# Turning attention probabilities by one VectorE instruction and twelve ScalarE moves, with four weight casts moved to VectorE

## The diff under test

One VectorE instruction transposes each 32x32 square of the whole 128x512 tile within its own 32 partitions into a new buffer `blocks`. Twelve ScalarE copies then move the off-diagonal squares to the partitions where they belong; the four diagonal ones are transposed by VectorE straight into place, as before. TensorE's value product waits for both engines. The high-part casts of the next group's four value-weight tiles leave ScalarE (after quarter 3 of each group) and are done by VectorE (before quarter 4). A buffer of DMA scratch is given a smaller size.

```diff
+        blocks = sb("blocks", [P, HALF])
+        turned_in = blocks[:, :].rearrange("p (j b k) -> p j b k", j=P // SQ, b=HB)
+        pt_b = pt[:, 0, :].rearrange("p (b q) -> p b q", b=HB)
...
                         nc.scalar.copy(vals[:, u, q % GROUP, :], J0[:, :]).then_inc(xv_sb, 1)
+                        act.wait_ge(xb_rdy, c + 1)
+                        for i in range(P // SQ):
+                            for j in range(P // SQ):
+                                if i != j:
+                                    ins = nc.scalar.copy(pt_b[j * SQ:(j + 1) * SQ, :, i * SQ:(i + 1) * SQ],
+                                                         turned_in[i * SQ:(i + 1) * SQ, j, :, :])
+                        ins.then_inc(xp_sb, 1)
...
-            def values_next(g):
-
-                for s in range(GROUP):
-                    pos = G0 + PER_GROUP + SLOT["v"][s]
-                    act.wait_ge(w_ld[slot_of(pos)], 16 * (pos // RING + 1) + PER_GROUP // RING * 16 * g)
-                    nc.scalar.activation(group_item(SLOT["v"][s])[2], ring[:, slot_of(pos), :], ACT.Copy)\
-                        .then_inc(w_hi, 1)
...
                 dve.wait_ge(xs_norm, c + 1)
+                nc.vector.transpose(turned_in, scb.rearrange("p b (j k) -> p j b k", k=SQ)).then_inc(xb_rdy, 1)
                 for i in range(P // SQ):
-                    for j in range(P // SQ):
-                        ins = nc.vector.transpose(
-                            pt[j * SQ:(j + 1) * SQ, 0, :].rearrange("p (b q) -> p b q", b=HB)[:, :, i * SQ:(i + 1) * SQ],
-                            scb[i * SQ:(i + 1) * SQ, :, j * SQ:(j + 1) * SQ])
-                ins.then_inc(xp_sb, 1)
+                    t = slice(i * SQ, (i + 1) * SQ)
+                    ins = nc.vector.transpose(pt_b[t, :, t], scb[t, :, t])
+                ins.then_inc(xp_own, 1)
...
-                    if m != "v":
-                        dve.wait_ge(w_ld[slot_of(pos)], 16 * (pos // RING + 1) + PER_GROUP // RING * 16 * g)
-                        nc.vector.tensor_copy(hi, ring[:, slot_of(pos), :]).then_inc(w_hi, 1)
+                    dve.wait_ge(w_ld[slot_of(pos)], 16 * (pos // RING + 1) + PER_GROUP // RING * 16 * g)
+                    nc.vector.tensor_copy(hi, ring[:, slot_of(pos), :]).then_inc(w_hi, 1)
                     split_lo(pos, base, hi, low, D)
...
+                    pe.wait_ge(xp_own, c)
                     pe.wait_ge(xp_sb, c)
...
-    nc = _bacc.Bacc("TRN2", target_bir_lowering=False, num_devices=1)
+    nc = _bacc.Bacc("TRN2", target_bir_lowering=False, num_devices=1, dynamic_dma_scratch_size=2048)
```

More of the change, by code:

```diff
@@ L187, in decoder_layer @@
             sem("xs_mm"), sem("xs_max"), sem("xs_exp"), sem("xs_rcp"), sem("xs_norm"), sem("bm_rdy"))
+        xb_rdy, xp_own = sem("xb_rdy"), sem("xp_own")
         xt_mm, xp_sb, xpv_mm, xo_hi, xo_lo, xo_mm, xo_add = (
@@ L575, in _ @@
                     first_quarters_split(*FIRST_SPLITS[q])
-                if q == GROUP - 1:
-                    values_next(0)
             with act.Fori(1, GROUPS - 1) as g:
@@ L580, in _ @@
                     quarter(8 * g + q, q, True, True)
-                    if q == GROUP - 1:
-                        values_next(g)
             def atile(b):
```

## The computation

```python
x = _rmsnorm(hidden_states, ln_weight)
h_q = (x @ w_q.T).reshape(b, lq, H, DH)
h_k = (key_value_states @ w_k.T).reshape(b, lk, H, DH)
h_v = (key_value_states @ w_v.T).reshape(b, lk, H, DH)
score = jnp.einsum('bqhd,bkhd->bhqk', h_q, h_k) + position_bias[None]
score = jax.nn.softmax(jnp.where(m, score, -jnp.inf), axis=-1)
attn = jnp.einsum('bhqk,bkhd->bqhd', score, h_v).reshape(b, lq, H * DH)
out = hidden_states + attn @ w_out.T
```

## The kernel as it stood

| what | before |
|---|---|
| median of 3 runs | 1047.91 us |
| profiled execution: time, span | 1047.7 us, 1045.9 us |
| TensorE matmul busy | 1021.5 us (98%) |
| VectorE busy | 781.6 us (75%) |
| ScalarE busy | 394.6 us (38%) |
| sixteen-block turn, all quarters | 960 instructions, 290.6 us, 303 ns each |
| granted TensorE clock, whole span | 0.997 of full |

### Profiler output for the unedited kernel

How to read it: one execution, slowest core, us unless ns; L and a number is a source line. 1 busy time by engine, 2 the same in 40 slices (tenths; PEclk the granted TensorE clock), 3 DMA queues, 4 the chain that set the end, 5 groups by cost and what they waited for, 6 DMA issues and landing times.

```text
span 1045.9 us, 16743 instructions
## 1 busy us (share of the span) xinstructions
PE 1021.5 (98%) x5468; PEld 856.3 (82%) x5468; DVE 781.6 (75%) x2684; ACT 394.6 (38%) x1179; POOL 157.5 (15%) x137
## 2 busy tenths in 40 slices
PE   8998998989999999999999999999999999999998
PEld 7877776778888888888888888888888888888886
DVE  7338788887887688768876887688678858885456
ACT  3137776544333433333333333333333334333331
POOL 2614413422000110000000000000000000000100
PEclk9999999989999999999999999999999999999999
DMA  7101201111120112011101120112012101200002
GB/s 258 61 21 41 62 1 42 41 43 62 59 75 17 46 56 61 10 45 55 60 13 43 55 60 13 43 55 60 13 43 57 58 13 58 59 12 1 2 1 81
DMA packets 33002, 48.42 MB, mean 46 GB/s; under 512 B 5056, under 2 KB 12224, under 8 KB 32960
## 3 DMA queue, kind: packets, MB, share of 16 engines
q1 hardware_dynamic: 30096, 46.67, 14.3%
q10 hardware_dynamic: 2864, 1.22, 0.5%
HBM read 45.78 MB, written 2.10 MB: 46 GB/s over the span
## 4 chain that ended last, share of the span: by engine, by line
PE 91%; DVE 5%; ACT 2%; issue 1%; DMA 0%; SPq 0%; DVEq 0%
PE bank L1019 24%; PE bank L1021 24%; PE bank L1020 24%; PE bank L1240 6%; PE bank L1229 5%; PE bank L1113 2%; PE bank L1152 1%; ACT sc L474 1%; PE bank L1122 1%; PE bank L1289 1%; PE bank L1303 1%; PE bank L1027 1%; DVE pt L880 0%; DVE r_x L661 0%; PE bank L1403 0%
## 5 line engine op out<-in xcount | busy, mean ns | idle before, releaser
L880 DVE STREAM_TRANSPOSE pt<-sc 32x128 f32<-32x128 f32 x960 | 290.6, 303 | 14.3
L311 POOL TENSOR_TENSOR bm<-maskb,pb 128x512 f32<-128x512 bf16 x64 | 75.0, 1171 | 715.6 <-DVE nmx L861 691.4
L524 ACT COPY qt<-bank 128x512 f32<-128x512 f32 x64 | 37.6, 588 | 281.6 <-PE bank L1021 281.6
L545 ACT ACTIVATE sc<-sc,nmx 128x128 f32<-128x128 f32 x256 | 99.8, 391 | 65.2 <-DVE nmx L861 65.2
L852 DVE TENSOR_TENSOR r_o<-bank,r_o 128x512 fp32r<-128x512 f32 x64 | 44.2, 691 | 102.9 <-ACT r_o L536 102.0
L1019 PE MATMUL bank<-r_q,r_c 128*128 128x512 f32 x256 | 105.1, 411 | 0.0
L1019 PE MATMUL bank<-r_x,r_a 128*128 128x512 f32 x256 | 99.8, 390 | 1.5 <-ACT vals L445 0.8
L1019 PE MATMUL bank<-r_q,r_o 128*128 128x512 f32 x256 | 100.7, 393 | 0.0
L1021 PE MATMUL bank<-r_q,r_c 128*128 128x512 f32 x256 | 100.3, 392 | 0.0
L1020 PE MATMUL bank<-r_q,r_c 128*128 128x512 f32 x256 | 100.2, 391 | 0.0
L1019 PE MATMUL bank<-r_c,r_a 128*128 128x512 f32 x256 | 99.9, 390 | 0.0
(11 more groups left out here) (177 smaller groups left out, 1956.7 us busy)
## 6 DMA issues: line engine op xcount, KB each, us to landing
ring<-in_xv SPq DMA_DIRECT2D x32, 256.0 KB, 2.7
ring<-in_xq SPq DMA_DIRECT2D x32, 256.0 KB, 2.9
ring<-in_xk SPq DMA_DIRECT2D x32, 256.0 KB, 2.7
ring<-in_xo SPq DMA_DIRECT2D x32, 256.0 KB, 2.9
ring<-in_ctx_t SPq DMA_DIRECT2D x8, 256.0 KB, 2.8
pb<-in_pos SPq DMA_DIRECT2D x32, 64.0 KB, 2.3
out_x<-acc SPq DMA_DIRECT2D x8, 256.0 KB, 2.0
vals<-in_conv_w SPq DMA_DIRECT2D x2, 768.0 KB, 9.4
```

The costliest lines, as they stand in the source:

```text
L311: nc.gpsimd.tensor_tensor(bm[:, q % 2, :, :], maskb[:, HB * n:HB * n + HB, :], pb[:, h, :].unsqueeze(1).broadcast_to((P, HB, P)), ALU.add)\
L524: nc.scalar.copy(qt[:], J0[:, :]).then_inc(xq_sb, 1)
L545: nc.scalar.activation(t, t, ACT.Exp, scale=-1.0, bias=nmx[:, 0, b:b + 1], accum_out=sums[:, 0, b:b + 1]).then_inc(xs_exp, 1)
L880: ins = nc.vector.transpose(pt[j * SQ:(j + 1) * SQ, 0, :].rearrange("p (b q) -> p b q", b=HB)[:, :, i * SQ:(i + 1) * SQ], scb[i * SQ:(i + ...
```

## Timing with the edit

About level: a run takes 0.36% less time than it did.

The changed kernel takes 1044.72 us (median of 6 runs, 1043.49 to 1045.63) against 1048.22 us for the kernel before (6 runs beside it, 1047.85 to 1049.14): a ratio of 0.9964, 95% interval 0.9951 to 0.9977, or 3.5 us. The execution that was profiled is the slowest of the six, 1045.63 us with a span of 1043.8 us, so the two traces differ by 2.1 us only.

A forecast was written before the change was run, and what follows sets the result against it. The prediction took TensorE to bound the kernel from about 290 us, so only quarter 0's shorter turn would pay: 2.8 us, perhaps 3, giving 1045.0 us, range 1043.5 to 1047.5.

The forecast's parts named there:

- TensorE bounds the rest, so the other 59 quarters gain and lose nothing.: Steady quarters, from about 290 us: value products never wait for the turned probabilities, so the change only uses up slack.
- VectorE saves about 2.9 us a quarter.: The turn on VectorE: twelve of sixteen blocks leave; whole-tile transpose about 0.9 us, four blocks left in place 1.3 us.
- ScalarE's twelve moves take 3.4 us and are off the path.: Steady quarter: twelve moves at 0.28 us each end near 577, about where ScalarE was idle until 577.37.
- the prediction's sum: Quarter 0: statistics end near 212.2, ScalarE's row norms start about 2.7 us earlier; total gain 2.8 us, perhaps 3.
- The wait shrinks from 5.0 to 2.2 us, and part of the slow restart may go.: TensorE's idle time before its turns in quarter 0 falls to about 2.2 us; the slow restart's share got no size.
- The way to the slower side: Strided moves of 0.6 us would end after 580, costing over 1 us in some 59 quarters, about 1115 us; slower 0.11.

## Looking back

### Why the prediction was right

The kernel became 3.5 us faster (1048.22 to 1044.72 us). The main cause of the measured gain is one place: the turn in quarter 0. VectorE's stretch from that turn to the row statistics fell from 5.08 to 1.87 us, and TensorE's wait for the second half of the rows fell with it from 4.99 to 1.78 us. With the new turn in quarter 0 alone the kernel took 1043.46 us against 1047.40 (ratio 0.9964, the same as the whole change, 1044.72 against 1048.22); with the old turn put back there alone it took 1047.71 us, as slow as before.

**TensorE bounds the rest, so the other 59 quarters gain and lose nothing.** Right. With everything of the change but its quarter 0 the ratio was 1.0003 (0.9994 to 1.0012), though VectorE was busy 167 us less over the span there (614.6 us against 781.6). In the steady quarters the value products stand 12.80 us apart before and 12.81 after.

**VectorE saves about 2.9 us a quarter.** Measured 3.21. The whole-tile transpose took 0.71 us, and the next one started 0.63 us behind it, where 0.9 had been estimated; the four in place took 1.21 us, with 1.3 estimated. Sixteen instructions of 128 elements a partition cost 303 ns each, one of 512 elements cost 711 ns. An estimate from these two is (711 - 303)/384 = 1.06 ns an element and about 167 ns of fixed cost in each, which the old turn paid sixteen times and the new one pays five times: eleven of them are 1.84 us. The other large part is that VectorE passes half as many elements a partition, 512 + 4 x 128 = 1024 for 16 x 128 = 2048, since the big transpose uses all 128 partitions and a block only 32: 1.09 us. What is left, 0.28 us, lies between the instructions. The Trainium skill says in "VectorE: DVE Perf Modes", in the section on the errata of SBUF sources, that a large tile pays this fixed latency once and many small tiles pay it each time; these rows agree, as far as the fixed part of the saving goes.

**ScalarE's twelve moves take 3.4 us and are off the path.** They took 3.68 us, 307 ns each and not 280. The prediction let TensorE's wait end by way of ScalarE's row norms, 2.7 us earlier. In quarter 0 the norms did start 2.6 us earlier, counted from the turn (at 213.33, behind ScalarE's own casts and 0.8 us after the statistics); yet VectorE's low parts kept it until 214.38 from centring the rows, and that was what TensorE waited for. So the prediction's sum took the path through ScalarE, while the work that ended the wait was VectorE's own. The first of the norms was done some 0.25 us before VectorE took it up (an estimate: 213.33 + 0.80, the length of a single one), so ScalarE came close to being the limit, and in a steady quarter it has 0.36 us left.

**The wait shrinks from 5.0 to 2.2 us, and part of the slow restart may go.** The wait shrank to 1.78, since all of the 3.21 us saved on VectorE came through. The restart is the term that was left without a price. With spare matmuls that keep TensorE busy while the rows come no earlier, the kernel before took 1045.83 us against 1047.40: TensorE at the lower clock behind its wait costs about 1.6 us. Over the whole span the granted clock had a mean of 0.996 to 0.998 in all 21 executions of the kernel before in that comparison, and of 1.000 in all eleven with the spare matmuls. With the wait at 1.78 us the clock seems to stay up often: a mean of 1.000 in three of six executions of the changed kernel and in three of five with the new turn in quarter 0 alone. Of the latter the three had a median of 1043.15 us, the other two 1044.14 and 1044.60. A mean doesn't tell where the clock fell: in the profiled execution of the changed kernel (0.996) it was also 0.57 from 12 to 16 us, so the count is a hint, and only the profiled executions show the place.

So an estimate of the sum from these numbers is 3.2 us for the wait, 0.8 for a restart saved in half of the executions, less up to 0.34 that the ScalarE moves give back in quarter 2: between 3.7 and 4.0 us, where the medians show 3.5 us with an interval of 2.4 to 5.1. The path to the gain was right. That 1045.0 us came within 0.3 us of the measured 1044.72 is partly luck: the gain was put at 2.8 to 3 us, with a wait reckoned 0.4 us too long and a restart hardly counted, and the kernel before measured 0.3 us slower in these runs (1048.22) than in the three that the prediction started from (1047.91).

**The way to the slower side**, moves of 0.6 us that hold back the copies of queries and keys, did not come about at 307 ns. A small piece of it did in the changed kernel with seven spare matmuls in the wait: TensorE goes on at full clock there, and the scores of quarter 2 come 0.34 us late behind the moves and three casts on ScalarE.

### What to carry to other kernels

Ask where the work that is made shorter stands on the path, not how often it is done: sixty turns became shorter by 3.2 us each, 190 us of VectorE's time, and one of them paid, the one with work behind it on the same engine that TensorE waited for. Price an idle gap of TensorE with what comes behind it: here 5.0 us of waiting cost 1.6 us more in a slow restart, and spare matmuls in the gap took that back without a change in the wait. Moving work to an idle engine is free only while that engine's own next duty stays clear; 57% busy ScalarE had 0.36 us left in a steady quarter, and was late once when TensorE went on at full clock.

### What the runs showed of the hardware

Small copies on ScalarE did not overlap. Twelve copies of 32x128 took 3.69 us, some 308 ns from start to start ((3.69 - 0.297)/11) at a mean length of 297 ns, whereas four casts of 128x512 in the kernel before took 2.19 us, some 522 ns from start to start ((2.19 - 0.625)/3) at some 625 ns each. The Trainium skill, in "ScalarE: Activation LUTs" under "What ACT_TABLE_LOAD costs", gives 186 ns + 0.833 ns an element for an ACTIVATE with immediate operands, 293 ns as an estimate for these copies, which agrees with 297; it also says that such instructions overlap by about 93 ns back to back, which the casts bear out (some 103 ns) and the moves do not. Whether the 32 partitions, the strided output or the change of partitions is the reason was not tried.

The granted clock did not follow the length of the idle time alone. After 1.78 us of it the clock fell to 0.50 in the profiled execution of the changed kernel and stayed at 1.00 in that of the kernel with the new turn in quarter 0 alone. The Trainium skill's "TensorE: Matmul & The Clock Gate", Part 1, gives this clock gate just two levels, and says that the point of the switch varies from run to run. The rows agree with both: in windows of 0.5 us from 210 to 226 us, the kernel before and the changed one show 0.50 or 1.00, but for the windows in which the clock changes.
